# A routed layer that adds its gated expert rows onto the output by indirect DMA, and takes one power per group of rows

## The chip, the cores and the metric

The kernel runs on one core of one Trainium2 chip. The metric is the device time of one execution in microseconds (us), the median of several runs. Its engines are PE (matrix multiplication, with PEld for weight loads), DVE (vector), ACT (scalar functions), POOL (general and indirect DMA) and SP (DMA issue).

## The reference

```python
x = x + attention(layernorm(x), W_Q, W_K, W_V, W_O)          # x: 32 x 256 x 128, 16 heads, causal with a bias
h = layernorm(x)
xn = h * rsqrt(mean(h * h) + eps) * ln_w                      # RMS norm on top of the layer norm
vals, idx = top_k(xn @ Wg + bg, 2)                            # 8 experts, two per token
w = softmax(vals)
out = x + sum over the two: w * ((silu(xn @ W1a[e] + b1a[e]) * (xn @ W1b[e] + b1b[e])) @ W2[e] + b2[e])
```

There are 8192 tokens; the hidden width is 512. All is float32.

## The kernel before

The kernel has two parts, each a block in which every engine runs its own written-out sequence; only semaphores order them against each other.

Part A is attention with routing. It goes over the 32 batches in a software pipeline of iterations `i` with two halves `h`, the middle ones in a loop of two batches. A batch is two tiles of 128 rows. Scores are made twice on PE (once for the row maxima, once for the exponentials), from an image of queries and keys (`roles`) that SP writes to memory and reads back as `km`, `qm` and `dense`; `maxT` carries the maxima. After attention DVE adds the result to x in place (`add_attention`, L610), which stays in SBUF as `xs`. For each group of two batches then:

- DVE saves mean and variance (`save_statistics`, L628 and L633). POOL turns the variances into one factor per row (`scale_group`, L445 to L453): the layer norm's deviation, and from that the RMS norm's, with a power for each, in seven linked steps.
- DVE fills the row buffer `xrows` with the normalised rows (`scaled_rows`, L645). There is one such buffer, so it waits until the rows of the group before have been scattered. PE transposes them (L882), computes the router's logits, and DVE picks the two best experts (`pick_step`, twelve linked small steps), keeping the two logits in `best`.
- PE counts rows per expert, and DVE works out for every row its slot in each expert's region (`places_of_rows`, L701 to L708). POOL then sends the rows with eight indirect DMAs (`send_rows`, L462), four in one half and four in the next, each of 128 rows of 132 floats. Column 128 of a row carries its place in the table of results, and the rest is empty. The last two groups use other buffers (`pk`, `last_slots`).

Once all is routed, DVE works out which expert each of 39 slots of 512 rows belongs to.

Part B is the experts, one slot `j` at a time, in a loop of two. SP loads the rows of a slot (`xg`); PE transposes them, makes the two hidden products in four chunks (`ab_ps`, L1298), and the output of the slot before (`y_psb`, L1319). ACT takes the silu of each chunk (`sa`, L1189), DVE multiplies (`hT`, L1234) and adds the output bias (`ys`, L1263). POOL scatters the 512 rows of `ys` to a table in memory with four indirect DMAs (L1161), as `result_now` says; there are two buffers of everything, and DVE waits before it overwrites `result_now` for the scatter of two slots before. In PE's order of a slot there stand: chunk 0, transposes, chunk 1, the output of the slot before, chunks 2 and 3.

When all has been scattered, the mix goes over 16 groups of four tiles: SP loads both expert rows of each token (`yg`, L1135), ACT weights the second (L1203), DVE weights the first and adds both to `xs` (L1276, L1281), and SP stores the sum (L1139).

## Time and profile before

| | us |
|---|---|
| runs | 1138.95, 1150.76, 1139.09; median 1139.09 |
| the profiled execution | 1140.71 |
| its span, first to last instruction | 1138.9 |
| PE, DVE, ACT, POOL busy | 947.2, 729.7, 506.9, 359.7 |

Times in rows are microseconds from the start of the span. Busy time is that in which an engine executes; a share of it over the whole span mixes the stages (attention to about 709 us, experts to 1093 us, mix to the end), which have different limits, so it is read by stage. Matmuls overlap in the pipeline, and a busy PE is not a PE at its peak. The granted clock is 1.00 for 2.4 GHz and 0.50 for 1.2 GHz.

### The profile page before, as it was taken

The page shows a single profiled execution, that of the slowest core. Times are in us where ns is not written, and L with a number is a line of the kernel's source. Part 1 is how long each engine was busy: PE and PEld are TensorE (multiplying, and loading weights), DVE is VectorE, ACT ScalarE, POOL GpSimd, SP SyncE. Part 2 cuts the span into 40 slices and gives each one's busy share as a digit, 9 for nine tenths or more (in the row PEclk, how much of TensorE's full clock was granted, in tenths as well). Part 3 has the DMA queues.
Part 4 walks back from the last instruction along what each step waited for, and adds up shares of the span by engine and source line. Part 5 has one row for each costly group of instructions (what it writes and reads, how often), then busy time and mean ns, then how long its engine had stood idle before and what let it go on. Part 6 is the DMA issues. An engine that isn't in the chain of part 4 may idle for free. (4 is left out here: it accounts for less than half of the span.)

```text
span 1138.9 us, 25577 instructions
## 1 busy us (share of the span) xinstructions
PE 947.2 (83%) x7172; PEld 733.4 (64%) x7237; DVE 729.7 (64%) x2005; ACT 506.9 (45%) x958; POOL 359.7 (32%) x467
## 2 busy tenths in 40 slices
PE   1589998889889888988798840899999999999930
PEld 0356766666566666666576530688888888888830
DVE  3457776678677677877677643465656565656538
ACT  0155554455445455555455510444444444444425
POOL 4000141342143134313422355144444444434320
PEclk9799998899899899999999965899999999999975
DMA  5655552454344345545644233321111111111139
GB/s 128 186 167 182 148 162 89 127 159 131 124 141 135 115 135 155 152 120 158 200 134 141 83 137 127 133 57 56 56 56 56 56 56 56 56 56 56 37 122 342
DMA packets 105859, 136.30 MB, mean 120 GB/s; under 512 B 15236, under 2 KB 69892, under 8 KB 105412
## 3 DMA queue, kind: packets, MB, share of 16 engines
q1 hardware_dynamic: 96728, 116.88, 34.2%
q0 software_dynamic: 9088, 18.89, 5.0%
q8 instruction: 21, 0.34, 0.1%
q14 instruction: 22, 0.18, 0.1%
HBM read 86.43 MB, written 52.72 MB: 122 GB/s over the span
## 5 line engine op out<-in xcount | busy, mean ns | idle before, releaser
L583 DVE TENSOR_REDUCE negmax<-sc 128x2 f32<-128x512 f32 (+1 forms) x384 | 246.1, 683 | 58.7 <-PE sc L860 55.4
L1298 PE MATMUL ab_ps<-xhl,w_now 128*128 128x512 f32 x936 | 236.1, 401 | 3.2 <-DVE w_now L1257 2.7
L499 ACT ACTIVATE pk<-sc 128x512 f32<-128x512 f32 x384 | 208.9, 598 | 64.9 <-PE sc L860 58.8
L1161 POOL DMA_INDIRECT expert_outputs<-ys,result_now x156 | 149.2, 957 | 247.8 <-DVE ys L1263 210.2
L1298 PEld LDWEIGHTS ab_ps<-xhl,w_now 128*128 128x128 f32 x936 | 171.4, 190 | 37.0 <-DVE w_now L1257 4.0
L1189 ACT ACTIVATE sa<-ab_ps,bias_now 128x512 f32<-128x512 f32 x156 | 107.6, 690 | 191.8 <-PE ab_ps L1298 188.9
L1234 DVE SCALAR_TENSOR_TENSOR hT<-ab_ps,bias_now,sa 128x512 f32<-128x512 f32 x156 | 116.9, 750 | 100.8 <-ACT sa L1189 80.0
L860 PE MATMUL sc<-km,dense 128*128 128x512 f32 x384 | 148.3, 468 | 17.7 <-DMA dense<-roles 17.7
L1319 PEld LDWEIGHTS y_psb<-w,hT 128*128 128x128 f32 x1248 | 145.3, 192 | 4.6 <-issue 1.4
L1319 PE MATMUL y_psb<-w,hT 128*128 x1248 | 145.7, 275 | 1.0 <-DVE hT L1234 1.0
L860 PE MATMUL sc<-qm,dense 128*128 128x512 f32 x384 | 145.9, 462 | 0.0
L426 POOL TENSOR_SCALAR var_eps<-mean_var 128x2 f32<-128x2 f32 x32 | 6.1, 191 | 381.1 <-DVE mean_var L554 380.2
L462 POOL DMA_INDIRECT expert_inputs<-xrows,slot_now x112 | 109.1, 974 | 39.7 <-issue 39.7
L505 ACT COPY oT<-x 128x512 f32<-128x512 f32 x64 | 37.6, 587 | 158.1 <-PE x L873 158.1
L831 PE MATMUL sc<-cb 128*128 128x256 bf16 x512 | 101.1, 276 | 2.4 <-DVE negmax L583 2.4
L870 PE MATMUL x<-pk,va 128*32 128x256 f32 x1024 | 85.9, 409 | 0.0
L860 PEld LDWEIGHTS sc<-km,dense 128*128 128x128 f32 x384 | 64.8, 197 | 30.5 <-DMA dense<-roles 20.0
L828 PE MATMUL sc<-cb 128*128 128x512 bf16 x192 | 65.5, 397 | 10.1 <-issue 7.6
L860 PEld LDWEIGHTS sc<-qm,dense 128*128 128x128 f32 x384 | 64.2, 194 | 11.1 <-issue 0.6
L831 PEld LDWEIGHTS sc<-cb 128*128 128x128 bf16 x512 | 45.1, 99 | 25.2 <-issue 15.6
L1263 DVE TENSOR_TENSOR ys<-y_psb,b 128x512 f32<-128x512 f32 x39 | 27.0, 692 | 44.3 <-PE y_psb L1319 44.3
L873 PE MATMUL x<-pk,va 128*32 128x128 f32 x1024 | 54.0, 284 | 0.0
(131 smaller groups left out, 1183.3 us busy)
## 6 DMA issues: line engine op xcount, KB each, us to landing
dense<-roles SPq DMA_DIRECT2D x256, 96.0 KB
roles<-hi SPq DMA_DIRECT2D x64, 256.0 KB
km<-roles SPq DMA_DIRECT2D x128, 96.0 KB
qm<-roles SPq DMA_DIRECT2D x128, 96.0 KB
xg<-expert_inputs SPq DMA_DIRECT2D x39, 264.0 KB, 2.8
roles<-lo SPq DMA_DIRECT2D x32, 256.0 KB
yg<-expert_outputs SPq DMA_DIRECT2D x32, 256.0 KB, 4.1
xs<-in_dram SPq DMA_DIRECT2D x8, 512.0 KB, 3.8
```

The lines of the kernel that those rows point to most:

```text
L462: nc.gpsimd.indirect_dma_start(xs_dram, bass.IndirectOffsetOnAxis(slots[:, choice, t:t + 1], 0), rows[:, t, choice, :], None).then_inc(sca ...
L499: nc.scalar.activation(out.rearrange("p g q -> p (g q)"), bank2(u, b), ACT.Exp).then_inc(exp_ready, 1)
L583: reduce(dst, src, AX.X, ALU.max, negate=True).then_inc(max_ready, 1)
L828: nc.tensor.matmul(bank, ident_bf, pattern, start=True, stop=False, skip_group_check=True)
L831: nc.tensor.matmul(diag, ident_bf, pattern[:, 0:2 * P], start=True, stop=False, skip_group_check=True)
L860: nc.tensor.matmul(bank_of(u, b), dense[:, par, p, w, b if u == 0 else u - 1, block], moving, start=False, stop=True, skip_group_check=Tru ...
L870: nc.tensor.matmul(X[1][32 * head:32 * head + 32, c * S:(c + 1) * S], va[:, par, 0, first_head + head, :], pk0[:, p, c, head, :], start=Tr ...
L1161: nc.gpsimd.indirect_dma_start(ys_dram, bass.IndirectOffsetOnAxis(result_now[:, 1 - s, t:t + 1], 0), ys[:, 1 - s, t, :], None).then_inc(y_ ...
L1189: nc.scalar.activation(sa[:, c % 2, :], ab_ps[c % 2][0][:, :], ACT.Silu, bias=bias_now[:, s, c:c + 1]).then_inc(silu_ready, 1)
L1234: stt(hT[:, s, c, :], ab_ps[c % 2][1][:, :], bias_now[:, s, FC + c:FC + c + 1], sa[:, c % 2, :], ALU.add, ALU.mult).then_inc(h_ready, 1)
L1298: last_i = nc.tensor.matmul(ab_ps[c % 2][ab][:, :], w1_now[:, s, wpart, ab, c * P:(c + 1) * P], xhl[:, s, xpart, :], start=m == 0, stop=m ...
L1319: last_i = nc.tensor.matmul(y_psb[o][:, t * D:(t + 1) * D], hT[:, o, c, t * P:(t + 1) * P], w2[:, bass.ds(e[0] * F + c * D, D)], start=c = ...
```

## The change

Part A:

- `scale_group` is one power. DVE multiplies and adds once where it copied the variance, so that the power of the result is the factor of both norms together.
- The picked logits are not kept; DVE subtracts the two, ACT takes the exponential at the end of a first half, and `places_of_rows` makes the two gates from it and writes them into column 129 of the rows, ahead of the slots.
- SP stores each batch's x, attention added, to the output as soon as `x1_ready` says so, in the second half of the iteration, ahead of the transfer of `maxT`.
- After routing DVE makes a table `must_land`: for each slot how many scattered DMAs of the other buffer POOL has to see landed. It asks for the slot before where the expert changes, and for one two slots further back where it stays.

Part B:

- A slot's rows bring their gates along (`gate_next`, `gate_now`). After the third silu, ACT waits for `ys` and multiplies its four tiles by the gates in place.
- POOL waits for that, loads its number from `must_land` into a register and waits for it, and sends the four tiles with an addition onto the rows of the output. Rows of the padding have an index past the output and are dropped.
- The table of results, the mix and its loads and stores are gone.

```diff
+                    if h == 1 and within(i - 2):
+                        sp.wait_ge(x1_ready, i - 1)
+                        sp.sem_inc(turn_s, 1)
+                        sp.dma_start(x1_rows[:, bass.ds(i - 2, 1), :],
+                                     xs[:, bass.ds(NT * (i - 2), NT), :].rearrange("p (b t) d -> p b (t d)", t=NT)
+                                     ).then_inc(x1_stored, 16)
...
                     pool.wait_ge(mv_saved, i - 2)
                     wait(pool, xf_ready, i - 4)
                     pool.sem_inc(turn_p, 1)
-                    link(nc.gpsimd.tensor_scalar(dev[0][:, :], var_now[:, :], 1.0, EPS, ALU.mult, ALU.add))
-                    link(tt(dev[1][:, :], dev[0][:, :], half, ALU.pow))
-                    link(tt(dev[2][:, :], dev[1][:, :], dev[1][:, :], ALU.mult))
-                    link(tt(dev[3][:, :], dev[2][:, :], var_now[:, :], ALU.mult))
-                    pool.sem_inc(turn_p, 1)
-                    link(nc.gpsimd.tensor_scalar(dev[4][:, :], dev[3][:, :], 1.0, RMS_EPS, ALU.mult, ALU.add))
-                    link(tt(dev[5][:, :], dev[4][:, :], half, ALU.pow))
-                    assert links[0] == 6
-                    tt(scale[:, :], dev[1][:, :], dev[5][:, :], ALU.mult).then_inc(scale_ready, 2)
+                    nc.gpsimd.tensor_tensor(scale[:, :], var_now[:, :], minus_half.to_broadcast([P, RT]),
+                                            ALU.pow).then_inc(scale_ready, 2)
...
+                    if h == 0 and sends_at(i, even):
+                        act.wait_ge(gap_ready, i - 3)
+                        act.sem_inc(turn_c, 1)
+                        nc.scalar.activation(gate[1][:, :], gate[0][:, :], ACT.Exp).then_inc(gap_exp, 2)
...
                     start = 0 if even else NT
-                    nc.vector.tensor_copy(var_now[:, start:start + NT], mv1[:, :, 1]).then_inc(mv_saved, 1)
+                    ts_(var_now[:, start:start + NT], mv1[:, :, 1], 1.0 + RMS_EPS, RMS_EPS * EPS, ALU.mult,
+                        ALU.add).then_inc(mv_saved, 1)
...
                     elif r == 1:
-                        nc.vector.tensor_copy(best[:, choice, bass.ds(2 * group2, RT)], first[:, choice, :])
+                        if choice:
+                            tt(gate[0][:, :], first[:, 1, :], first[:, 0, :], ALU.subtract).then_inc(gap_ready, 2)
                         done = tt(marks[:, :, :], lg[:, :, :], over_e(first[:, choice, :]), ALU.is_equal)
...
-                        dve.wait_ge(chain_c, 5 * (i - 5) + 2 * links[0])
+                        dve.wait_ge(chain_c, 7 * (i - 5) + 2 * links[0])
...
                     link(reduce(slot[:, :, :], places[:, :, :, :], AX.X, ALU.add))
-                    link(nc.vector.tensor_copy(rows_and_slots(i)[1][:, :, :], slot[:, :, :]))
-                    assert links[0] == 5
+                    rows, slots = rows_and_slots(i)
+                    dve.wait_ge(gap_exp, i - 3)
+                    link(ts_(gate[2][:, :], gate[1][:, :], 1.0, None, ALU.add))
+                    link(nc.vector.reciprocal(rows[:, :, 0, D + 1], gate[2][:, :]))
+                    tt(rows[:, :, 1, D + 1], rows[:, :, 0, D + 1], gate[1][:, :], ALU.mult)
+                    link(nc.vector.tensor_copy(slots[:, :, :], slot[:, :, :]))
+                    assert links[0] == 7
                     dve.sem_inc(slots_ready, 2)
...
+                nc.vector.memset(same_expert[:, 0:1], 0.0)
+                link(tt(same_expert[:, 1:n_], expert_f[:, 1:n_], expert_f[:, 0:n_ - 1], ALU.is_equal))
+                stt(must_land[:, :], same_expert[:, :], -64.0, landed_rows, ALU.mult, ALU.add).then_inc(order_known, 1)
...
-                def load_results(q, m):
-                    for choice in range(2):
-                        rows = ys_dram[choice * TILES * P:(choice + 1) * TILES * P, :].rearrange("(p t) d -> p t d", p=P)
-                        sp.dma_start(yg[:, m, choice, :, :], rows[:, bass.ds(QT * q, QT), :]).then_inc(y_loaded[m], 16)
...
-                sp.wait_ge(out_stored, 16 * QUADS)
+                sp.wait_ge(x1_stored, 16 * NB)
...
-                def iteration(k, s, e, nxt, mid, last):
-                    if last:
-
-                        pool.wait_ge(y_ready, 2 * k + s)
+                def landing_needed(first, n):
+                    return nc.values_load_multi_w_load_instructions(must_land[0:1, bass.ds(first + 1, n)], [pool.engine],
+                                                                    min_val=64, max_val=64 * SLOT_TILES)[1]
+
+                def iteration(k, s):
+                    o, slot = 1 - s, 2 * k + s - 1
+                    known = isinstance(slot, int) and slot < 3
+                    landed = 64 * k if known else landing_needed(slot, 1)[0]
+                    pool.wait_ge(y_weighted, slot + 1)
+                    pool.sem_inc(turn, 1)
+                    if not known or slot > 0:
+                        pool.wait_ge(y_scattered[s], landed)
                         pool.sem_inc(turn, 1)
-                        for t in range(4):
-                            nc.gpsimd.indirect_dma_start(
-                                ys_dram, bass.IndirectOffsetOnAxis(result_now[:, 1 - s, t:t + 1], 0),
-                                ys[:, 1 - s, t, :], None).then_inc(y_scattered[1 - s], 16)
-                slot_schedule(pool, iteration, load=False)
+                    for t in range(4):
+                        nc.gpsimd.indirect_dma_start(
+                            out_rows, bass.IndirectOffsetOnAxis(result_now[:, o, t:t + 1], 0),
+                            ys[:, o, t, :], None, bounds_check=TILES * P - 1, oob_is_err=False,
+                            compute_op=ALU.add).then_inc(y_scattered[o], 16)
+                pool.wait_ge(x1_stored, 16 * NB)
+                pool.wait_ge(order_known, 1)
+                for j in range(1, 4):
+                    iteration(j // 2, j % 2)
+                with pool.Fori(2, SLOT_TILES // 2, 1) as k:
+                    for s in range(2):
+                        iteration(k, s)
+                for j in range(SLOT_TILES - 1, SLOT_TILES + 1):
+                    iteration(j // 2, j % 2)
...
+                        if last and c == 2:
+                            act.wait_ge(y_ready, j)
+                            for t in range(4):
+                                last_a = nc.scalar.activation(ys[:, 1 - s, t, :], ys[:, 1 - s, t, :], ACT.Identity, bias=0.0,
+                                                              scale=gate_now[:, 1 - s, t:t + 1])
+                            last_a.then_inc(y_weighted, 1)
...
-                with act.Fori(0, QUADS // 4, 1) as k:
-                    for m in range(4):
-                        act.wait_ge(y_loaded[m], 32 * (k + 1))
-                        for t in range(QT):
-                            last = nc.scalar.activation(yg[:, m, 1, t, :], yg[:, m, 1, t, :], ACT.Identity, bias=0.0,
-                                                        scale=weight[:, 1, bass.ds(QT * (4 * k + m) + t, 1)])
-                        last.then_inc(second_weighted, 1)
...
-                tt(t64[0][:, :], best[:, 1, :], best[:, 0, :], ALU.subtract).then_inc(exp_wanted, 1)
-                dve.wait_ge(exp_done, 1)
-                link(ts_(t64[2][:, :], t64[1][:, :], 1.0, None, ALU.add))
-                link(nc.vector.reciprocal(weight[:, 0, :], t64[2][:, :]))
-                link(tt(weight[:, 1, :], weight[:, 0, :], t64[1][:, :], ALU.mult))
...
                         dve.wait_ge(next_taken, j)
                         wait(dve, y_scattered[o], 64 * (k if s else k - 1))
-                        nc.vector.tensor_copy(result_now[:, o, :], result_next[:, o, :]).then_inc(next_moved, 1)
+                        nc.vector.tensor_copy(result_now[:, o, :], result_next[:, o, :])
+                        nc.vector.tensor_copy(gate_now[:, o, :], gate_next[:, o, :]).then_inc(next_moved, 1)
...
                             dve.wait_ge(next_moved, j)
-                        nc.vector.tensor_copy(result_next[:, o, :], xg[:, o, :, D].bitcast(u32)).then_inc(next_taken, 1)
+                        nc.vector.tensor_copy(result_next[:, o, :], xg[:, o, :, D].bitcast(u32))
+                        nc.vector.tensor_copy(gate_next[:, o, :], xg[:, o, :, D + 1]).then_inc(next_taken, 1)
...
-                def mix(k, m):
-                    q = 4 * k + m
-                    dve.wait_ge(y_loaded[m], 32 * (k + 1))
-                    for t in range(QT):
-                        tile = bass.ds(QT * q + t, 1)
-                        last = stt(yg[:, m, 0, t, :], yg[:, m, 0, t, :], weight[:, 0, tile],
...
-                    dve.wait_ge(second_weighted, q + 1)
-                    tt(xs[:, bass.ds(QT * q, QT), :], yg[:, m, 0, :, :], yg[:, m, 1, :, :], ALU.add).then_inc(mixed, 1)
...
+                            np.tile(np.arange(2 * TILES // 4 + E + 2) - 1.0, (P, 1)),
+                            np.tile(64.0 * np.maximum(np.arange(2 * TILES // 4 + E + 2) // 2, 1), (P, 1))],
                            1).astype(np.float32)
...
-    empty[:, P] = 2 * TILES * P + np.arange(15 * 512)
-    result_rows = (np.arange(2)[None, None, :] * TILES * P + np.arange(TILES)[None, :, None]
-                   + TILES * q[:, None, None]).astype(np.uint32)
+    empty[:, P] = TILES * P
+    tile = np.arange(TILES)[None, :, None]
+    result_rows = (tile // 2 * S + 2 * q[:, None, None] + tile % 2 + np.zeros((1, 1, 2))).astype(np.uint32)
```

On POOL, at the first group behind the loop of part A, the order was as follows; `dev` are the intermediate columns, `cf` holds the exponent.

```order
L445 TENSOR_SCALAR dev<-var_now 128x4
L446 TENSOR_TENSOR dev<-dev,cf 128x4
L447 TENSOR_TENSOR dev<-dev 128x4
L448 TENSOR_TENSOR dev<-dev,var_now 128x4
L450 TENSOR_SCALAR dev<-dev 128x4
L451 TENSOR_TENSOR dev<-dev,cf 128x4
L453 TENSOR_TENSOR scale<-dev 128x4
L462 DMA expert_inputs<-xrows,slot_now 73216x132 x8
```

At the same place POOL now has these, from the deviation of the next batch on.

```order
L435 TENSOR_SCALAR var_eps<-mean_var 128x2
L438 TENSOR_TENSOR rstd<-var_eps,cf 128x2
L435 TENSOR_SCALAR var_eps<-mean_var 128x2
L438 TENSOR_TENSOR rstd<-var_eps,cf 128x2
L446 TENSOR_TENSOR scale<-var_now,cf 128x4
L456 DMA expert_inputs<-xrows,slot_now 73216x132 x8
```

Six operations between the deviation and the sends are gone.

On DVE, in the loop of part A, the end of `places_of_rows` was this (the register rows are the waits between linked steps).

```order
L707 TENSOR_REDUCE slot<-places 128x8
L699 REGISTER_ALU
L708 CAST slot_now<-slot 128x8
L699 REGISTER_ALU
L576 REGISTER_ALU
L583 TENSOR_REDUCE negmax<-sc 128x2
```

Now it reads as follows.

```order
L707 TENSOR_REDUCE slot<-places 128x8
L699 REGISTER_ALU
L710 TENSOR_SCALAR gate<-gate 128x4
L699 REGISTER_ALU
L711 RECIPROCAL xrows<-gate 128x4
L699 REGISTER_ALU
L712 TENSOR_TENSOR xrows<-xrows,gate 128x4
L713 CAST slot_now<-slot 128x8
L699 REGISTER_ALU
L574 REGISTER_ALU
L581 TENSOR_REDUCE negmax<-sc 128x2
```

Three operations, two of them linked, have moved in ahead of the slots and of the next maxima.

On ACT, at the end of a slot in the loop of part B, the weights' split and the last two silus stood like this.

```order
L1179 ACTIVATE w_now<-w,ln_w 128x1024
L1188 REGISTER_ALU
L1189 ACTIVATE sa<-ab_ps,bias_now 128x512
L1188 REGISTER_ALU
L1189 ACTIVATE sa<-ab_ps,bias_now 128x512
```

Now there is this.

```order
L1175 ACTIVATE w_now<-w,ln_w 128x1024
L1184 REGISTER_ALU
L1185 ACTIVATE sa<-ab_ps,bias_now 128x512
L1190 ACTIVATE ys<-ys,gate_now 128x128 x4
L1184 REGISTER_ALU
L1185 ACTIVATE sa<-ab_ps,bias_now 128x512
```

The four products have come in between the third and the fourth silu.

## Rows read from the trace of the kernel before

**Rows 1.** Stages: length, busy us of PE, PEld, DVE, ACT, POOL, clock, DMA, GB/s.

```profile
100.00:600.00 500.00, 451.61 (x3877) 319.07 (x3930) 368.29 (x1188) 253.29 (x530) 153.90 (x237) 0.96 0.47 142
729.80:1092.80 363.00, 361.95 (x2293) 322.11 (x2291) 215.33 (x374) 161.00 (x224) 145.41 (x152) 1.00 0.18 54
1092.80:1138.90 46.10, 0.00 (x0) 0.00 (x0) 29.35 (x81) 20.44 (x64) 3.82 (x4) 0.56 0.79 279
```

**Rows 2.** Chain that ended last, behind the last matmuls: start, length, what.

```profile
1092.90 0.70 DVE ys L1263
...
1098.19 2.23 DMA expert_outputs<-ys,result_now
```

**Rows 3.** Waits from 100 to 600 us: total, times, longest.

```profile
DVE xrows L645 <- DMA expert_inputs<-xrows,slot_now: 36.9, 10, 5.8
```

**Rows 4.** PE in order of time, the row transposes: start, length, [idle before <-releaser].

```profile
173.86 1.12 PE L882 MATMUL x<-cf,xrows 128*128 128x128 f32 x4 [4.91 <-DVE xrows L645]
...
376.01 0.66 PE L882 MATMUL x<-cf,xrows 128*128 128x128 f32 x4 [2.42 <-DVE xrows L645]
416.46 0.66 PE L882 MATMUL x<-cf,xrows 128*128 128x128 f32 x4 [2.19 <-DVE xrows L645]
...
641.38 0.63 PE L882 MATMUL x<-cf,xrows 128*128 128x128 f32 x4 [0.65 <-DVE xrows L645]
```

**Rows 5.** A stretch of 4 us behind a wait, columns as in rows 1.

```profile
380.00:384.00 4.00, 4.00 (x31) 2.21 (x33) 2.75 (x10) 0.00 (x0) 0.00 (x0) 0.50 0.53 148
```

**Rows 6.** POOL in order of time, from one group's deviation to the next.

```profile
356.02 0.19 POOL L426 TENSOR_SCALAR var_eps<-mean_var 128x2 f32<-128x2 f32 x1 [24.35 <-DVE mean_var L554]
...
396.71 0.19 POOL L426 TENSOR_SCALAR var_eps<-mean_var 128x2 f32<-128x2 f32 x1 [24.06 <-DVE mean_var L554]
...
397.77 0.19 POOL L445 TENSOR_SCALAR dev<-var_now 128x4 f32<-128x4 f32 x1
398.12 1.01 POOL L446 TENSOR_TENSOR dev<-dev,cf 128x4 f32<-128x4 f32 x1 [0.15 <-POOL dev L445]
...
402.28 1.06 POOL L462 DMA_INDIRECT expert_inputs<-xrows,slot_now  x1 [0.59 <-issue]
...
411.25 0.96 POOL L462 DMA_INDIRECT expert_inputs<-xrows,slot_now  x1 [0.30 <-issue]
...
433.93 0.19 POOL L426 TENSOR_SCALAR var_eps<-mean_var 128x2 f32<-128x2 f32 x1 [20.59 <-DVE mean_var L554]
```

**Rows 7.** DVE in the same group: the slots, and the next group's rows.

```profile
398.56 0.22 DVE L707 TENSOR_REDUCE slot<-places 128x8 f32<-128x64 f32 x1
398.88 0.17 DVE L708 CAST slot_now<-slot 128x8 uint32<-128x8 f32 x1
...
415.30 1.11 DVE L645 TENSOR_SCALAR xrows<-xs,mv_all,scale 128x128 f32 x4 [3.15 <-DMA expert_inputs<-xrows,slot_now]
```

**Rows 8.** One slot of the experts on DVE, ACT, PE and POOL.

```profile
914.42 0.69 DVE L1263 TENSOR_TENSOR ys<-y_psb,b 128x512 f32<-128x512 f32 x1 [1.14 <-PE y_psb L1319]
...
917.20 0.75 DVE L1234 SCALAR_TENSOR_TENSOR hT<-ab_ps,bias_now,sa 128x512 f32<-128x512 f32 x1 [0.63 <-ACT sa L1189]
...
915.00 0.69 ACT L1189 ACTIVATE sa<-ab_ps,bias_now 128x512 f32<-128x512 f32 x1 [3.24 <-PE ab_ps L1298]
916.39 0.69 ACT L1189 ACTIVATE sa<-ab_ps,bias_now 128x512 f32<-128x512 f32 x1 [0.70 <-PE ab_ps L1298]
...
918.59 1.63 PE L1298 MATMUL ab_ps<-xhl,w_now 128*128 128x512 f32 x6
...
915.92 0.96 POOL L1161 DMA_INDIRECT expert_outputs<-ys,result_now  x1 [4.78 <-DVE ys L1263]
```

**Rows 9.** SP's queue in the group of rows 6.

```profile
412.89 0.65 SPq L405 DMA_DIRECT2D qm<-maxT  x1
```

**Rows 10.** ACT in the mix, and the drain that ends POOL's block.

```profile
1104.27 1.28 ACT L1203 ACTIVATE yg<-yg,weight 128x128 f32<-128x128 f32 x4 [16.31 <-DMA yg<-expert_outputs]
...
L1024 POOLq DRAIN  x1: 7207/7207/7207, 1095.6 to 1095.6; - x1
```

More of the change, by code:

```diff
@@ L155, in build_program @@
             first = sba("first", [P, 2, RT], fp32)
+            gate = [sba(f"gate{i}", [P, RT], fp32) for i in range(3)]
             foremost = sba("foremost", [P, 2, RT], fp32)
@@ L162, in build_program @@
             slot_now = sba("slot_now", [P, 2, RT], u32)
-            dev = [sba(f"dev{i}", [P, RT], fp32) for i in range(6)]
             var_now = sba("var_now", [P, RT], fp32)
@@ L180, in build_program @@
             slots_ready = sem("slots_ready")
+            gap_ready = sem("gap_ready")
+            gap_exp = sem("gap_exp")
             mv1 = sba("mv1", [P, NT, 2], fp32)
@@ L1141, in _ @@
-                out_rows = out.rearrange("b (p t) d -> p b (t d)", p=P)
-                for m in range(4):
-                    load_results(m, m)
-                with sp.Fori(0, QUADS // 4 - 1, 1) as k:
-                    for m in range(4):
-                        store(4 * k + m)
-                        load_results(4 * k + 4 + m, m)
-                for m in range(4):
-                    store(QUADS - 4 + m)
-                sp.wait_ge(out_stored, 16 * QUADS)
+                sp.wait_ge(x1_stored, 16 * NB)
@@ L1169, in _ @@
-                nc.scalar.activation(t64[1][:, :], t64[0][:, :], ACT.Exp).then_inc(exp_done, 1)
                 act.wait_ge(routed, 1)
@@ L1268, in _ @@
                 slot_schedule(dve, iteration)
-                def mix(k, m):
-                    q = 4 * k + m
-                    dve.wait_ge(y_loaded[m], 32 * (k + 1))
-                    for t in range(QT):
-                        tile = bass.ds(QT * q + t, 1)
-                        last = stt(yg[:, m, 0, t, :], yg[:, m, 0, t, :], weight[:, 0, tile],
-                                   xs[:, tile, :].rearrange("p a d -> p (a d)"), ALU.mult, ALU.add)
-                    last.then_inc(half_mixed, 1)
-                    dve.wait_ge(half_mixed, q + 1)
-                    dve.wait_ge(second_weighted, q + 1)
-                    tt(xs[:, bass.ds(QT * q, QT), :], yg[:, m, 0, :, :], yg[:, m, 1, :, :], ALU.add).then_inc(mixed, 1)
-                with dve.Fori(0, QUADS // 4, 1) as k:
-                    for m in range(4):
-                        mix(k, m)
             @block_b.tensor
```

52 lines of the change are left out of this document (14 added, 38 removed).

## The prediction

> **What bounds the kernel now.** Read the busy times by stage first [rows 1]. In the expert stage (729.8 to 1092.8 us) PE is busy 361.95 of 363 us at full granted clock, so the 39 slots run at PE's pace, one per 9.52 us; anything the other engines gain there is worth nothing, and anything they lose counts only where it reaches PE. In the last 46.1 us PE has nothing to do, and the DMA queues work: this is the mix, reading two expert rows per token back, weighting and storing. The chain of waits shows what comes before it: DVE adds the last bias at 1092.90, and the last POOL send of 1098.19 lands 2.23 us later [rows 2]. In attention PE is busy 451.61 of 500 us at a mean clock of 0.96 [rows 1], so some 48 us of it are waits. The list of waits names the largest: DVE's L645, which fills the row buffer `xrows`, waits 36.9 us in ten groups until the group before has been scattered [rows 3], and PE's transposes L882 behind it wait in turn. There are thirteen such rows on PE, one per group of two batches, from 4.91 to 0.65 us; two of them are shown in between [rows 4]. After some of them the granted clock falls: in the stretch after the 2.42 us wait at 376.01 it is 0.50, that is 1.2 instead of 2.4 GHz [rows 5].
>
> Why does the scatter land late? POOL's rows give it in order [rows 6]: the two operations of the next batch's deviation (from 396.71), then from 397.77 the seven linked steps of `scale_group`, of which each power takes 1.01, and only 0.59 us after the last of these, at 402.28, the first of eight sends; the eighth starts at 411.25. The slots for these sends were ready on DVE at 398.88 + 0.17 = 399.05 [rows 7]. So POOL's own chain, not the data, holds the sends, and DVE gets the buffer at 415.30 after a wait of 3.15 [rows 7].
>
> **One power per group.** Six of seven POOL operations go. The power then ends at 397.77 + 1.01 = 398.78, and the sends wait for DVE's slots instead. These come later than now, since the gate enters the same linked chain: two more links at the 0.32 us between L707 and L708 [rows 7], and an unlinked product of about 0.1: 0.75 in all, so 399.8. Between DVE's end and POOL's first send lie 0.81 us in the expert stage (914.42 + 0.69 to 915.92) [rows 8]. The first send starts at 400.6 to 400.8, not 402.28: 1.5 us earlier, and the eighth with it. If only the 0.59 us of now is needed [rows 6], it is 1.9; if the landing were set by the reads that SP queues at that time, it is 0. I take 1.5, as the eight sends keep a steady 1.28 us spacing ((411.25 - 402.28) / 7) [rows 6]. PE's wait shrinks by as much: twelve times 1.5 and once all of 0.65, **18.7 us**. The most is 12 x 1.9 + 0.65 = 23.5.
>
> **The clock.** The period from 356.02 to 396.71 is 40.69 us with a wait of 2.42 and the clock at 0.50 afterwards; the next, to 433.93, is 37.22 with 2.19 [rows 4 to 6]. Without the difference of the waits the clock drop costs 3.2 us. There are four such periods, behind waits of 2.4 to 3.0; waits of up to 2.26 in the loop show no drop. Shortened by 1.5 all four stand at 1.5 or less, so I take all four back: **12.8 us**; bounds 0 and, with the two longest waits (4.91 and one of 5.3) thrown in, 19.
>
> **What attention gets.** DVE's 0.75 us stand ahead of the third pair of maxima; DVE then idles for PE and ACT within the same half, so this is absorbed; uncovered it would be 0.75 a group, 12 us. Copying `best` goes, the subtraction and the adjusted variance replace copies. ACT's exponential of four columns comes where ACT waits for PE, at the half's end, and is the function that attention uses anyway. On SP the x store stands before `qm<-maxT`, issued at 412.89 [rows 9]; an issue of that size is of the order of the 0.65 there, and PE needs that row only in the next half, some 9 us on. x1 itself is added well before, so SP's new wait is met; behind it would stand only `maxT`. Zero for all of these. The final groups of attention have the same POOL chain ahead of their sends, but also longer DVE chains after them: **1.0 us**, bounds 0 and 1.5.
>
> **The expert stage.** ACT scales four tiles after the third silu. The mix did the same in 1.28 us for four [rows 10]. ys ends at 915.11, the silu before at 915.69, so the products run from 915.6 to 916.9, and the fourth silu starts at 916.8, not 916.39 [rows 8]: 0.4 late. Its hT, 917.20 to 917.95, then ends at 918.35, and PE needs it at 918.59 [rows 8]. That leaves 0.24 us: zero, but if the cover is gone, 0.15 a slot, 6 us. Two DVE copies of four columns stand where DVE waits for ACT. POOL sends 1.3 us later in the slot, out of 4.78 us of idle time [rows 8]; its register load and its wait stand in there too. Where the expert changes, the wait needs the sends of the slot before: about 4.7 us of issue and 2.23 of landing [rows 2] are past when 9.52 have gone, so it is met.
>
> **The end.** DVE's last ys ends at 1093.60 [rows 2]; ACT adds 0.1 + 1.28; POOL starts 0.81 later, at 1095.8, and four sends take 4 x 1.26 - 0.30 = 4.74, to 1100.5. Now the last send is over at 1099.15 (1098.19 + 0.96) and POOL's drain ends at 1095.6 + 7.2 = 1102.8, 3.65 later [rows 10]; that gives 1104.2, and 0.2 to close: 1104.4 against 1138.9, **34.5 us**. The trace has no accumulating send. Lower bound: by the reference's inputs the experts fill 37 of the 39 slots, so the last two drop all their rows, and the end could come 3 us sooner. Upper: a send that costs double adds 3.8. I take the plain send, the only one of this shape. Collectives: The Full Stack (the Trainium skill, "The bandwidth ceiling") says that adding in the DMA takes two source reads, hence two read descriptors where a copy has one. By that a send would cost an estimated half more, which is 6.96 us a slot and still hidden, and the end would be 1.9 us later, 1075.
>
> **Sum.** 34.5 + 18.7 + 12.8 + 1.0 = 67.0. The profiled execution took 1140.71 (span 1138.9); less 67.0 that is 1073.7, and the median of the three runs lies 1.6 lower, 1072.1. I say **1073**.
>
> **Rivals.** (1) The clock still falls after the shorter waits: 1073 + 12.8 = 1086. For it: a drop also follows the 0.65 us wait at 641.38, though among thinner work. (2) The scatter lands no earlier, as SP reads `km` and `dense` just then: from the eighth send's start to DVE's 415.30 are 4.05 us, against 2.23 at the end [rows 2, 6, 7], so it does contend. Without both attention terms: 1073 + 31.5 = 1104. (3) Slower: accumulating sends pace the experts. A slot costs POOL 4 x (d + 0.30). Up to d = 2.08 us PE covers it; slower than before by over 1% needs 11.5 us a slot, d = 2.6, 2.7 times the 0.96 of now. At three times (2.87) a slot is 12.7, and 38 x 3.2 + 8 makes about 1202. Against it: the stage moves only 54 GB/s with the DMA engines busy 18% [rows 1], so rate is no limit; only POOL's issue or serial read-and-add can be. DMA: Bandwidth & Descriptors (the Trainium skill, "Rules for kernel authors") says that an accumulate reads its destination and writes it later, which is what makes such a serial cost possible; no row here shows it. (4) The waits don't tell experts apart and POOL waits at every slot: by the sum above the wait is met anyway, so the time stays 1073. (5) ACT's products delay PE: 1079.
>
> **How the numbers follow.** Forecast with (4) and small deviations 0.57, (1) 0.18, (2) 0.11, (3) 0.07, (5) 0.07. The low end takes 1.9 us per group, the two other clock drops and the dropped last rows: 1060. The high end takes in (2) with a dearer end: 1106. A measurement of this kernel tells about 1% (11 us) from no change. Faster by that: all but (3) and a few of (2): 0.90; same 0.03; slower 0.07.
>
> **What would show it.** In the profile after: no stage of DMA behind PE's last matmul and an end some 12 us after it; POOL's first send 1.5 us earlier relative to DVE's slots and one power before; PE's waits at the row transposes at 0.3 to 1.5, with a clock of 1.0 behind them; slots still 9.52 us apart; POOL idle in each slot. The prediction is wrong if slots grow longer (sends), if the row transposes still wait 2 us, or if attention's periods do not fall to 35.7.

## The result, and the profile after

The changed kernel takes 1061.19 us (median of 4 runs, 1058.34 to 1063.52) against 1144.92 for the kernel before on the same chip: a ratio of 0.9284, 95% interval 0.921 to 0.9358. Its profiled execution has a span of 1059.5 us, 79.4 less than the 1138.9 before. The forecast was 1073, with 1060 to 1106 as its range, so the time lies near the low end. The ratio, like those further on, leaves out runs over 1.5% above the fastest of the same kernel, such as the one of 1160.44 us among the four of before, while the medians keep them.

Where the 79.4 us come from is read by cutting both traces at the same events. The cuts are the first and last row transposes of the loop, the first expert matmul, PE's last matmul and the end.

| stretch | before, us | after, us | saved | forecast |
|---|---|---|---|---|
| start to first row transposes | 134.65 | 137.83 | -3.2 | 0 |
| first to last row transposes of the loop | 506.7 | 458.3 | 48.4 | 31.5 |
| from there to the first expert matmul | 75.9 | 72.8 | 3.1 | 1.0 |
| first expert matmul to PE's last | 375.4 | 376.5 | -1.0 | 0 |
| PE's last matmul to the end | 46.2 | 14.1 | 32.1 | 34.5 |

The first line is probably not the change's: in the ten kernels of the experiments the same event stands at 135.5 to 139.6 us, in the kernel with the old stores and the old mix at 137.6. The one profile of before shows a quick start.

The stages of the kernel after, with the columns of [rows 1]:

```profile
100.00:560.00 460.00, 438.95 (x3936) 311.42 (x3989) 376.44 (x1229) 255.46 (x545) 129.43 (x161) 0.99 0.57 164
...
669.00:1045.50 376.50, 374.53 (x2336) 331.49 (x2336) 227.65 (x462) 208.28 (x385) 239.31 (x151) 0.99 0.36 53
1045.50:1059.50 14.00, 0.00 (x0) 0.00 (x0) 0.69 (x1) 1.28 (x4) 8.54 (x6) 0.60 0.03 1
```

In attention PE is busy 439 of 460 us at a clock of 0.99, where it was 452 of 500 at 0.96. In the expert stage PE is still busy throughout, but POOL's busy time has gone from 145 to 239 us. The last stage has shrunk from 46.1 to 14.0 us, with the DMA queues nearly empty.

PE's row transposes, in order of time, answer to [rows 4]:

```profile
382.02 0.66 PE L890 MATMUL x<-cf,xrows 128*128 128x128 f32 x4
416.88 0.60 PE L890 MATMUL x<-cf,xrows 128*128 128x128 f32 x4
...
525.53 1.09 PE L890 MATMUL x<-cf,xrows 128*128 128x128 f32 x4 [5.09 <-DVE xrows L644]
```

No bracket stands behind the first two: PE no longer waits. Of the thirteen waits before, 36.2 us in sum, one is left: 5.09 us in the group in which SP issues one large load of empty rows (L348, at 514.47). No run tests whether that load is its cause. The period is now 34.86 us in this group, and 34.5 to 34.9 in eight of the ten ahead of that load.

POOL in that group, in order of time [rows 6]:

```profile
399.42 0.19 POOL L435 TENSOR_SCALAR var_eps<-mean_var 128x2 f32<-128x2 f32 x1 [18.19 <-DVE mean_var L552]
399.70 0.69 POOL L438 TENSOR_TENSOR rstd<-var_eps,cf 128x2 f32<-128x2 f32 x1
400.36 1.01 POOL L446 TENSOR_TENSOR scale<-var_now,cf 128x4 f32<-128x4 f32 x1
403.20 1.05 POOL L456 DMA_INDIRECT expert_inputs<-xrows,slot_now  x1 [1.84 <-DVEq L715]
...
412.14 0.96 POOL L456 DMA_INDIRECT expert_inputs<-xrows,slot_now  x1 [0.30 <-issue]
```

And DVE, the slots and the next group's rows [rows 7]:

```profile
402.14 0.16 DVE L713 CAST slot_now<-slot 128x8 uint32<-128x8 f32 x1
...
415.17 1.11 DVE L644 TENSOR_SCALAR xrows<-xs,mv_all,scale 128x128 f32 x4 [0.28 <-issue]
```

The power ends at 401.37, the slots come at 402.30, and POOL waits 1.84 us for them: the data now hold the sends, not POOL's chain. DVE finds the row buffer free, where it waited 3.15 us. In four of the ten groups ahead of the large load it still waits for the buffer, 0.4 to 0.9 us, but PE behind it does not.

One slot of the experts, ACT and then POOL [rows 8]:

```profile
1009.84 0.69 ACT L1185 ACTIVATE sa<-ab_ps,bias_now 128x512 f32<-128x512 f32 x1 [3.24 <-PE ab_ps L1266]
1010.42 1.27 ACT L1190 ACTIVATE ys<-ys,gate_now 128x128 f32<-128x128 f32 x4
```

```profile
907.68 1.55 POOL L1151 DMA_INDIRECT out_dram<-ys,result_now  x1 [2.44 <-ACT ys L1190]
...
917.22 1.55 POOL L1151 DMA_INDIRECT out_dram<-ys,result_now  x1 [2.44 <-DMA out_dram<-ys,result_now]
...
1008.67 1.55 POOL L1151 DMA_INDIRECT out_dram<-ys,result_now  x1 [0.30 <-issue]
1012.66 1.55 POOL L1151 DMA_INDIRECT out_dram<-ys,result_now  x1 [2.43 <-DMA out_dram<-ys,result_now]
```

A send now takes 1.55 us, not 0.96, and four take 7.1 us of a 9.54 us slot. Two idle times of one length, 2.44, are put down once to ACT and once to a landing. Such a name is the event seen last, not always the one waited for: ACT's products end at 1011.69 and POOL starts 0.97 later, and within an expert the wait asks only for a slot further back.

The end, on DVE, ACT and POOL, answers to [rows 2]; the line behind them is the drain of POOL's block [rows 10]:

```profile
1045.58 0.69 DVE L1246 TENSOR_TENSOR ys<-y_psb,b 128x512 f32<-128x512 f32 x1 [2.94 <-PE y_psb L1287]
...
1046.30 1.28 ACT L1190 ACTIVATE ys<-ys,gate_now 128x128 f32<-128x128 f32 x4 [5.64 <-DVE ys L1246]
...
1048.53 1.55 POOL L1151 DMA_INDIRECT out_dram<-ys,result_now  x1 [0.38 <-issue]
...
1054.09 1.55 POOL L1151 DMA_INDIRECT out_dram<-ys,result_now  x1 [0.30 <-issue]
...
L1032 POOLq DRAIN  x1: 9430/9430/9430, 1049.9 to 1049.9; - x1
```

### The profile page after: what moved, and what is told of

It is laid out like the page before. It is cut to its first block and busy times, and to the rows that moved or that the text cites. A ratio compares the mean times of both kernels' runs of the same rounds, so it can differ in the third digit from the quotient of the medians.

```text
span 1059.5 us, 25611 instructions
## 1 busy us (share of the span) xinstructions
PE 928.6 (88%) x7172; PEld 721.6 (68%) x7237; DVE 712.0 (67%) x2034; ACT 528.1 (50%) x1065; POOL 425.9 (40%) x372
## 5 line engine op out<-in xcount | busy, mean ns | idle before, releaser
L1151 POOL DMA_INDIRECT out_dram<-ys,result_now x156 | 247.9, 1589 | 152.6 <-DMA out_dram<-ys,result_now 60.8
L868 PE MATMUL sc<-km,dense 128*128 128x512 f32 x384 | 145.0, 459 | 22.0 <-DMA dense<-roles 22.0
L878 PE MATMUL x<-pk,va 128*32 128x256 f32 x1024 | 81.4, 390 | 0.0
L1175 ACT ACTIVATE w_now<-w,ln_w 128x1024 fp32r x39 | 44.6, 1143 | 24.4 <-issue 24.4
L1240 DVE SCALAR_TENSOR_TENSOR w_now<-w,ln_w,w_now 128x1024 fp32r<-128x1024 f32 x39 | 50.7, 1301 | 6.2 <-ACT w_now L1175 6.2
```

The lines of the kernel that those rows point to most:

```text
L868: nc.tensor.matmul(bank_of(u, b), dense[:, par, p, w, b if u == 0 else u - 1, block], moving, start=False, stop=True, skip_group_check=Tru ...
L878: nc.tensor.matmul(X[1][32 * head:32 * head + 32, c * S:(c + 1) * S], va[:, par, 0, first_head + head, :], pk0[:, p, c, head, :], start=Tr ...
L1151: nc.gpsimd.indirect_dma_start(out_rows, bass.IndirectOffsetOnAxis(result_now[:, o, t:t + 1], 0), ys[:, o, t, :], None, bounds_check=TILES ...
```

## The experiments

Theory 1 for attention is the prediction's mechanism with a larger size: POOL's own chain held the sends, and it alone made PE's waits. Its rival is that part of the gain belongs to the other edits. For the expert stage the theory is that the sends and their waits are covered by PE; its rival is that they are not.

Each median below is of 4 runs unless the text says otherwise. Four kernels ran beside one set of runs of the kernel before (the power alone, the old chain, copying sends, a wait at every slot; before 1147.82 us, 9 runs), four beside another (two more powers, copying with waits, a fifth send, the gate between; before 1133.17, 11 runs). These medians of before lie 1.3% apart, so each ratio is against its own set, and differences of a few us are read from the traces.

### The one power alone, on the kernel before

DVE's multiply-add, which takes the place of its copy of the variance, goes with the power.

```diff
-                    link(nc.gpsimd.tensor_scalar(dev[0][:, :], var_now[:, :], 1.0, EPS, ALU.mult, ALU.add))
...
-                    tt(scale[:, :], dev[1][:, :], dev[5][:, :], ALU.mult).then_inc(scale_ready, 2)
+                    nc.gpsimd.tensor_tensor(scale[:, :], var_now[:, :], minus_half.to_broadcast([P, RT]),
+                                            ALU.pow).then_inc(scale_ready, 2)
```

> The kernel before with only the one power per group; outputs of the experts are still mixed in a stage of their own at the end. Theory 1 (POOL's chain alone held the sends in attention, and the whole gain between the first and the last row transposes, 48.4 us, and some 3 us behind them are its doing): no PE wait at the row transposes in the loop, periods of 34.5 to 34.9 us, and a time 48 to 52 us under before, 1088 to 1092. Theory 2 (part of the gain comes from the other edits, the order of SP's issues with the x store or the gate on DVE): waits of 0.5 to 1 us stay, periods 35.7, and the time is at most the 32.5 us lower that the prediction's terms for attention and its end give, 1107.

Measured: 1090.37 us, ratio 0.9606 (0.9537 to 0.9676). PE's row transposes as a group (count | busy, mean ns | idle before):

```profile
L866 PE MATMUL x<-cf,xrows 128*128 128x128 f32 x56 | 8.9, 283 | 4.6 <-DVE xrows L629 4.6
```

Only the wait behind the large load is left. The loop takes 455.9 us, 50.8 less than before, the periods ahead of the large load are 34.1 to 35.3 us, and the end is 46.7 us, against 46.2. So the power alone gives all of attention's gain, and the x store and the gate add none.

### The old chain in the changed kernel

```diff
-                    nc.gpsimd.tensor_tensor(scale[:, :], var_now[:, :], minus_half.to_broadcast([P, RT]),
-                                            ALU.pow).then_inc(scale_ready, 2)
+                    link(nc.gpsimd.tensor_scalar(dev[0][:, :], var_now[:, :], 1.0, EPS, ALU.mult, ALU.add))
...
+                    tt(scale[:, :], dev[1][:, :], dev[5][:, :], ALU.mult).then_inc(scale_ready, 2)
```

> The changed kernel with the seven linked POOL operations put back. In the changed kernel the power ends 0.93 us before the slots are ready; seven steps take 2.9 us more, so the first send starts about 1.7 us later. Theory 1: PE's waits at the row transposes return at 1.5 to 2.5 us with half clock behind some of them, most of the 48 us is lost again: 1095 to 1110. Theory 2 (the gain belongs to the other edits): at most a third is lost, under 1078.

Measured: 1117.00 us, ratio 0.9834 (0.9729 to 0.994). The same group of rows:

```profile
L906 PE MATMUL x<-cf,xrows 128*128 128x128 f32 x56 | 10.4, 315 | 36.1 <-DVE xrows L660 36.1
```

The 36.1 us of waits are back, as many as before the change, and the end is 14.1 us. The time is 7 us over the expected range: the loop takes 511.4 us, 4.7 more than before, with seven periods of over 40 us where before had six. The theory holds in its mechanism; why one more period fell to the lower clock is not shown. How long the wait was does not tell. The wait of 2.66 us at 258.27 and the one of 2.43 at 298.90 are followed by these stretches, columns as in [rows 1]:

```profile
258.50:270.50 12.00, 11.63 (x77) 8.25 (x76) 7.36 (x22) 4.42 (x10) 0.00 (x0) 0.72 0.28 66
299.50:311.50 12.00, 11.50 (x94) 8.31 (x93) 9.76 (x30) 6.90 (x15) 0.00 (x0) 1.00 0.48 132
```

### Two more powers in the changed kernel

```diff
+                    for m in range(2):
+                        nc.gpsimd.tensor_tensor(spare[:, :], var_now[:, :], minus_half.to_broadcast([P, RT]),
+                                                ALU.pow).then_inc(spare_chain, 2)
+                        pool.wait_ge(spare_chain, 2 * (i - 4) + 2 * (m + 1))
```

> The changed kernel with two more linked powers on POOL in each group, whose results are thrown away. POOL's chain then ends 2.3 us later, at 21.3 us after the row transposes of the group before, and the first send starts at 21.9 in place of 20.85, 1.05 us late. DVE's first row of xrows starts at 34.0 to 34.7, and PE, which is 1.17 us behind it, waits 0.7 to 1.4 us in each of some eleven groups. Theory 1 (the prediction's: waits of 1.5 us or less leave the clock at 1.00): 8 to 15 us lost, 1069 to 1076. Theory 2 (its first rival: the clock falls behind these waits too): 3.2 us more in about half of the groups, 1085 or more.

Measured: 1073.32 us, ratio 0.9513 (0.9463 to 0.9562). PE's row transposes, in order of time:

```profile
386.96 0.66 PE L896 MATMUL x<-cf,xrows 128*128 128x128 f32 x4 [0.87 <-DVE xrows L650]
422.70 0.66 PE L896 MATMUL x<-cf,xrows 128*128 128x128 f32 x4 [0.79 <-DVE xrows L650]
```

The stretch that holds eight such waits, columns as in [rows 1]:

```profile
100.00:460.00 360.00, 345.79 (x3065) 239.59 (x3065) 291.43 (x948) 200.50 (x427) 118.88 (x144) 1.00 0.56 158
```

The first send starts at 21.84 us behind the last row transposes, 1.0 later than in the kernel after, and PE waits 0.5 to 1.1 us per group. The clock stays at 1.00: the full 2.4 GHz through all of them. The loop is 11.9 us longer. This is theory 1, and it puts the point at which the sends make PE wait between the 20.85 us of most groups in the kernel after and these 21.84.

### Copying sends

```diff
-                            ys[:, o, t, :], None, bounds_check=TILES * P - 1, oob_is_err=False,
-                            compute_op=ALU.add).then_inc(y_scattered[o], 16)
+                            ys[:, o, t, :], None, bounds_check=TILES * P - 1, oob_is_err=False).then_inc(y_scattered[o], 16)
```

> The changed kernel with its expert rows copied to the output by the same sends in place of added onto it: the addition is left out. Theory A (adding makes a send dearer): a send takes 0.96 us as those of attention, not 1.55, POOL's last four end 2.4 us sooner, and the time is 2 to 4 us lower, 1057 to 1059. Theory B (the bounds check makes it dearer): a send stays at 1.55 us and the time at 1061.

Measured: 1063.36 us, ratio 0.9379 (0.9313 to 0.9445). The sends (shortest/median/longest ns):

```profile
L1151 POOL DMA_INDIRECT out_dram<-ys,result_now x156: 978/982/1909, 690.0 to 1054.2; - x156
...
DMA to landing us min/median/max: 2.1/2.3/4.1
```

In the kernel after the same two lines read:

```profile
L1151 POOL DMA_INDIRECT out_dram<-ys,result_now x156: 1547/1548/2593, 688.2 to 1054.1; - x156
...
DMA to landing us min/median/max: 2.7/3.3/4.3
```

So the addition costs 0.57 us of POOL's time per send and 1.0 us until landing; the bounds check hardly shows (0.98 against the 0.96 of attention's sends, which have none, though their rows are of 132 floats). The end behind PE's last matmul is 11.9 us, not 14.1, as theory A has it. The whole time is not lower, against its expectation: in this execution PE's last matmul ends 1.8 us later (1047.24 against 1045.42), 1.1 of it in the start, which takes up most of the 2.2.

### A wait for landing at every slot

```diff
-                stt(must_land[:, :], same_expert[:, :], -64.0, landed_rows, ALU.mult, ALU.add).then_inc(order_known, 1)
+                stt(must_land[:, :], same_expert[:, :], 0.0, landed_rows, ALU.mult, ALU.add).then_inc(order_known, 1)
```

> The changed kernel with POOL waiting at every slot until the slot before has landed, not only where the expert changes. Theory A (the prediction's: the wait is met anyway): from a slot's first send to its fourth 5.55 us, landing 3.3 us behind that at the median, makes 8.9 us, under the slot's 9.54, and the time stays at 1061 within 3 us. Theory B (POOL begins to pace the slots: with the register load, the wait and the issue, some 0.9 us, a turn takes 9.75): up to 0.2 us a slot, 8 us, 1069, and PE waits at y or DVE at result_now.

Measured: 1073.37 us, ratio 0.9455 (0.9387 to 0.9523). POOL over one turn:

```profile
888.56 1.56 POOL L1151 DMA_INDIRECT out_dram<-ys,result_now  x1 [2.53 <-DMA out_dram<-ys,result_now]
...
894.20 1.55 POOL L1151 DMA_INDIRECT out_dram<-ys,result_now  x1 [0.30 <-issue]
898.38 1.56 POOL L1151 DMA_INDIRECT out_dram<-ys,result_now  x1 [2.63 <-DMA out_dram<-ys,result_now]
```

And who on DVE waits, total and times:

```profile
DVE result_now L1224 <- DMA out_dram<-ys,result_now: 49.1, 28, 3.5
```

This turn takes 9.82 us (888.56 to 898.38), and the 38 turns 9.74 in the mean, over PE's 9.54. POOL falls behind, DVE waits for `result_now`, the expert stage takes 380.1 us, and 20.5 us instead of 14.1 are left behind PE's last matmul: theory B, at 10 us rather than 8 (3.7 in the expert stage, 6.4 behind it). The median is 12.2 higher; the rest lies ahead of the experts, where the edit changes nothing.

### Copying sends with a wait at every slot

The two edits above together.

> The changed kernel with POOL waiting at every slot for the landing of the slot before, and with rows copied, not added: the addition is left out. Theory A (the waits at every slot cost 12 us only because an adding send takes 1.55 us and lands 3.3 us after its start): with 0.98 and 2.3 a turn takes 3.85 + 2.3 + 0.9 = 7.05 us, PE paces again, and the time is that of the copying kernel without these waits, 1063 within 3 us. Theory B (the waits cost by themselves, by their register loads and the round of the semaphore): 1069 or more.

Measured: 1060.46 us, ratio 0.9398 (0.935 to 0.9446). POOL at two slots:

```profile
888.12 0.98 POOL L1151 DMA_INDIRECT out_dram<-ys,result_now  x1 [4.71 <-ACT ys L1189]
...
897.67 0.98 POOL L1151 DMA_INDIRECT out_dram<-ys,result_now  x1 [3.80 <-ACT ys L1189]
```

Slots are 9.55 us apart again and POOL waits for ACT. The waits cost hardly anything by themselves: the expert stage takes 376.9 us against 376.4 in the copying kernel without them, and the end 11.9 in both. They cost 10 us above because an adding send is 0.57 us longer and lands 1.0 us later.

### A fifth send

```diff
-                    for t in range(4):
+                    for t in range(5):
                         nc.gpsimd.indirect_dma_start(
-                            out_rows, bass.IndirectOffsetOnAxis(result_now[:, o, t:t + 1], 0),
-                            ys[:, o, t, :], None, bounds_check=TILES * P - 1, oob_is_err=False,
+                            out_rows, bass.IndirectOffsetOnAxis(result_now[:, o, t:t + 1] if t < 4 else nowhere[:, :], 0),
+                            ys[:, o, t % 4, :], None, bounds_check=TILES * P - 1, oob_is_err=False,
```

The counts of landed sends that the waits ask for grow with it, from 64 to 80 a slot.

> The changed kernel with a fifth send per slot, all of whose rows are dropped. Theory A (the prediction's bound: PE covers POOL as long as a slot's sends with their 0.30 us gaps stay under its time): 5 x 1.85 = 9.25 us a slot, under 9.54; only the end is 1.85 longer: 1063 to 1064. Theory B (the turn from one slot to the next costs POOL more than a gap between two sends: 0.9 us with the register load and two waits): 9.85 to 10.2 us a slot, 0.3 to 0.6 over, 12 to 25 us more, 1073 to 1086.

Measured: 1073.33 us, ratio 0.9515 (0.9466 to 0.9564). POOL, two slots within an expert and a turn at which it waits:

```profile
898.53 1.55 POOL L1153 DMA_INDIRECT out_dram<-ys,nowhere  x1 [0.31 <-issue]
900.38 1.55 POOL L1153 DMA_INDIRECT out_dram<-ys,result_now  x1 [0.30 <-issue]
...
907.80 1.55 POOL L1153 DMA_INDIRECT out_dram<-ys,nowhere  x1 [0.31 <-issue]
...
1008.76 1.56 POOL L1153 DMA_INDIRECT out_dram<-ys,result_now  x1 [2.02 <-DMA out_dram<-ys,nowhere]
```

The time is theory B's, the mechanism is neither's. Within an expert the turn costs no more than a gap between two sends, and a slot takes 9.27 us (898.53 to 907.80), as theory A has it. But POOL has no idle time left, and at nine turns it waits 2.0 to 2.7 us for a landing. Four sends hide such a wait; five win back only 0.27 us of it per slot. The expert stage grows to 382.4 us and the end to 21.4, of which 1.85 are the fifth send of the last slot itself. A send whose rows are all dropped takes the same 1.55 us.

### The gate between the links, and a send per weighted tile

```diff
-                    link(ts_(gate[2][:, :], gate[1][:, :], 1.0, None, ALU.add))
...
+                    beside(tt(place[:, :, :], X[1][:, 0:RT * E].rearrange("p (t e) -> p t e", t=RT),
+                              next_rows[:, :].unsqueeze(1).to_broadcast([P, RT, E]), ALU.add),
+                           ts_(gate[2][:, :], gate[1][:, :], 1.0, None, ALU.add))
...
-                            last_a.then_inc(y_weighted, 1)
+                                nc.scalar.activation(ys[:, 1 - s, t, :], ys[:, 1 - s, t, :], ACT.Identity, bias=0.0,
+                                                     scale=gate_now[:, 1 - s, t:t + 1]).then_inc(y_weighted, 1)
```

> The changed kernel with the three gate steps put between the links of the places chain, so that they add no link, and with each of the four expert tiles sent as soon as ACT has weighted it. Theory 1 (what the gate's links cost still shows): 0.5 us in each of the last two groups, up to 2.4 us in the loop (458.3 in the changed kernel, 455.9 with the power alone) and 0.9 us at the end: 1057 to 1060. Theory 2 (PE's pace in the loop hides the links): 2 us or less, 1059 to 1061.

Measured: 1057.15 us (6 runs, 1053.77 to 1059.91), ratio 0.936 (0.9319 to 0.9401). To compare it with the changed kernel on one chip, both ran once more.

> The changed kernel once more, beside the next run on one chip. Theory 1 (the gate's links and the late first send still cost 4 us): it is 3 to 5 us longer than the kernel with the gate between the links. Theory 2 (the two times of 1061 and 1057 differ by their chips and starts alone): within 1.5 us of it.

> The kernel with the gate between the links and with a send per weighted tile, once more, beside the changed kernel on one chip. Theory 1: the loop from the first to the last row transposes takes 455 us against 458, the end 13.3 against 14.1, and the median is 3 to 5 us under the changed kernel's. Theory 2: the two medians are within 1.5 us.

Measured: the changed kernel 1062.77 us (6 runs, 1060.09 to 1065.76), ratio 0.9344 (0.9289 to 0.94); the one with the gate between 1058.66 us (6 runs, 1056.37 to 1061.36), ratio 0.9305 (0.9251 to 0.936). Its median is 4.1 us lower, as in the first pair (1061.19 and 1057.15) and as theory 1 has it. The two intervals still overlap, but five of its six runs lie below all six of the other. The end on POOL of the first of its two executions:

```profile
1045.46 1.55 POOL L1158 DMA_INDIRECT out_dram<-ys,result_now  x1 [0.39 <-ACT ys L1197]
...
1051.02 1.55 POOL L1158 DMA_INDIRECT out_dram<-ys,result_now  x1 [0.31 <-issue]
```

The first send of the last slot follows `ys` (from 1044.10) by 1.36 us, where it was 2.23 in the kernel after, and the end takes 13.3 us both times against 14.1. The first send of a group in attention starts at 20.45 to 20.50 us, 0.4 earlier.

The whole loop takes 454.9 and 452.4 us against 458.3 and 454.8, but two executions of the same kernel differ by up to 3.5 there, at its start and behind the large load. The eight periods between these are steadier. On PE they begin and end with these row transposes, in the changed kernel and then with the gate between, on one chip:

```profile
208.08 0.60 PE L890 MATMUL x<-cf,xrows 128*128 128x128 f32 x4
...
485.41 0.60 PE L890 MATMUL x<-cf,xrows 128*128 128x128 f32 x4
```

```profile
208.95 0.60 PE L894 MATMUL x<-cf,xrows 128*128 128x128 f32 x4
...
484.36 0.60 PE L894 MATMUL x<-cf,xrows 128*128 128x128 f32 x4
```

They take 277.3 us in both executions of the changed kernel, and 275.4 and 275.5 with the gate between. The other four kernels with the attention of the changed one take 277.1 to 280.0. In the changed kernel DVE waits for the row buffer in some of these groups, by 0.4 to 0.9 us, and with the gate between in none. So 1.9 of the 4 us lie there and 0.8 at the end; the rest has no place that is shown.

## Why the prediction was right or wrong, by its own steps

**The sum, 67.0 us.** The traces give 79.4. The loop gave 16.9 more than its two terms and the end of attention 2.1 more; the start took 3.2, the expert stage 1.0 and the end 2.4 away. The time is inside the range partly by luck: without these unrelated losses it would have been some 5 us below the low end.

**POOL's chain, not the data, holds the sends.** Right, and the one power alone shows it: 50.8 us of attention with it, all the waits back without it.

**"PE's wait shrinks by as much: twelve times 1.5 and once all of 0.65, 18.7 us".** This is the term that was mis-sized. The waits shrank by 31.1 us, 36.2 to 5.1, more than the 23.5 that it called the most. In a period at full clock, DVE's slots and POOL's first send, before and then after, are these:

```profile
436.09 0.17 DVE L708 CAST slot_now<-slot 128x8 uint32<-128x8 f32 x1
439.50 1.06 POOL L462 DMA_INDIRECT expert_inputs<-xrows,slot_now  x1 [0.59 <-issue]
```

```profile
436.68 0.17 DVE L713 CAST slot_now<-slot 128x8 uint32<-128x8 f32 x1
437.74 1.05 POOL L456 DMA_INDIRECT expert_inputs<-xrows,slot_now  x1 [1.83 <-DVEq L715]
```

Measured from the row transposes of the group before (416.46 and 416.88), the first send went from 23.04 to 20.86 us, 2.2 earlier, not 1.5: the slots came only 0.2 later (19.80 to 19.97), not 0.75. With the power alone, which has no gate, they come at 19.5, and with the old chain and the gate at 20.3. So the gate costs 0.5 of the 0.75, and the slots come 0.3 earlier where PE no longer waits. Then the landing came sooner as well: DVE got the buffer 3.9 to 4.9 us behind the eighth send's start before, and at most 3.0 to 3.8 us behind it after. Why it lands sooner is not shown, but with it the second rival falls. The upper bound of 1.9 took in neither. The run with two more powers shows that the sum went past the point at which PE waits at all.

**The clock, 12.8 us.** What the loop saved beyond the waits is 48.4 - 31.1 = 17.3 us. Five periods of before are over 40 us besides the one that ends at the large load, not four, and five times the 3.2 us of the prediction are 16.0. The granted clock itself agrees: between the first and the last row transposes it stands at 0.50 for 44.4 us before, in six stretches in which PE is busy 40.2 us, and for 10.2 us after, in one in which PE is busy 7.4. Half of what PE's busy time there has lost is 16.4 us. That short waits leave the clock alone is right in the loop and was the question of the first rival: eight waits of 0.5 to 1.1 us with 1.00 throughout. For longer ones the length of the wait doesn't tell. The prediction had the drops "behind waits of 2.4 to 3.0", but the trace of before has this one among them, and the clock from it to the next row transposes (528.49) is 1.00:

```profile
491.43 0.66 PE L882 MATMUL x<-cf,xrows 128*128 128x128 f32 x4 [2.75 <-DVE xrows L645]
```

With the old chain back, waits of 2.24 and 2.66 us were followed by periods of 40.83 and 40.63 us, waits of 2.43 and 2.85 by 37.75 and 36.91. What else decides stays open.

**The end of attention, 1.0 us.** It gave 3.1, over its bound of 1.5. Both last groups gained, 1.9 and 1.7 us between their row transposes. Ahead of the first, the clock before is at 0.50 for 3.4 us (643.98 to 647.39, behind the wait of 0.65) and after it is not; half of that, 1.7, makes most of the 1.9. For the second, DVE's rows wait 2.28 us for POOL's scale itself before (at 678.82), and after they don't. The prediction counted only the sends behind it.

**The end, 34.5 us.** 32.1 us; the step that failed is "I take the plain send". With copying sends the end is 11.9 us, which is 34.3 under before, within 0.2 of the sum. Each adding send costs 0.57 us more, 4 x 0.57 = 2.3, and 14.1 - 11.9 = 2.2. The estimate drawn from Collectives: The Full Stack (the Trainium skill, "The bandwidth ceiling"), where the addition of a ring's reduce step reads two sources, was 1.44 us a send and 1.9 us at the end; the trace has 1.55 and 2.2. Whether a second read is the reason here, no run shows. The drain behind the last send is 3.67 us (1055.64 to 1059.31), as the prediction took it (3.65). The last two slots' sends, whose rows are dropped, are no shorter, so its lower bound does not exist.

**The expert stage, zero.** Slots are 9.54 us apart, against 9.52, and the stage is 1.0 us longer. That is far from the 6 us of the fifth rival, ACT's products delaying PE, which falls. Of the additions in attention, taken as zero, the gate on DVE costs the loop some 1.9 us, as the kernel with the gate between the links shows. The x store on SP shows no cost.

**Rival 4, a wait at every slot, at the same time.** Wrong: it costs 10 us by the stages and 12 by the medians. Its "about 4.7 us of issue and 2.23 of landing" was built on the copying send; with adding ones it is 5.6 from the first send to the last and 4.2 from there to the next slot's first, 9.8. That the program waits only where the expert changes is worth those 10 us.

**Rival 3, sends that pace the experts.** It didn't come about, but the bound on it was too high. Five sends of 1.55 us load POOL as four of 2.01 would, under the 2.08 that the prediction called covered, and cost 12 us, 1.85 of them the last fifth send itself, as a POOL with 0.27 us of idle time a slot cannot win back the landings at the changes. DMA: Bandwidth & Descriptors (the Trainium skill, "Rules for kernel authors") says that an accumulate reads its destination and writes it later; the landing at 3.3 us against 2.3 for copies agrees with that.

## What to carry to other kernels

An engine that only issues can hold the whole loop: compare when its data are ready with when its first send starts, and where its own chain lies between them, shorten that chain before anything else. A wait does not shrink in step with its cause: look for the point at which it ends, which the undisturbed period gives, and count all of it where the sends get past that. Where two dear operations must follow each other, an order by what really conflicts (here the expert) keeps their landing off the engine's turn; price the turn with the operation's own duration and landing, not those of its plain form.

## What the runs showed of the hardware that was not expected

An indirect send of 128 rows of 512 bytes holds POOL 0.98 us when it copies and 1.55 us when it adds (the adding one whether its rows are written or all dropped); it lands 2.3 and 3.3 us after its start at the median. Of the waits of over 2 us in front of PE's row transposes some are followed by half the clock for a stretch (0.72 in the 12 us behind one of 2.66) and some of the same length are not (1.00 behind one of 2.43).
